# The edge stage of a graph layer with the segment sums taken one batch later and ScalarE's flushes first in its batch

## The chip, the cores and the metric

The kernel runs on one core of a Trainium2 chip. The metric is the device time of one execution in microseconds. Before the change the median of three runs is 1261.84 us (1260.83 to 1264.86).

## The reference, cut to what matters

The whole kernel computes one layer on 3125 nodes with 256 features: a layer norm, a graph attention over 53125 sorted edges, a linear-attention mix, and a mixture of eight experts. The change touches only the graph attention (8 heads of 32):

```python
scores = jnp.einsum('ehd,ehd->eh', k[src], q[dst]) * COEF
smax   = jax.ops.segment_max(scores, dst, num_segments=N)
ex     = jnp.exp(scores - smax[dst])
denom  = jax.ops.segment_sum(ex, dst, num_segments=N)
probs  = ex / jnp.maximum(denom[dst], 1e-20)
message = jax.ops.segment_sum(v[src] * probs[:, :, None], dst, num_segments=N)
```

## The kernel before, in words

**Stages.** `project_stage` computes keys, values and queries and builds tables from the edge list. `edge_stage` is the graph attention. `sublayer_stage` projects its result, and `expert_stage` is the mixture of experts.

**How the edges are tiled.** The edges are sorted by destination. A *step* is up to 128 edges whose destinations lie in one tile of 128 nodes (25 tiles). There are 440 steps (`STEPS`), four steps make a *batch* (`BS`, 110 batches), four batches make a *chunk* of 16 steps (`CH`, 28 chunks, the last one half full). Each engine runs one loop over the time steps `first` = 0, 1, 2, ... (`over`, line 831), written out in full and not as a hardware loop; `ph` is `first` modulo 4. The engines are tied by semaphores alone.

**What happens to a batch.** At time `first` the keys and values of batch `first` have been gathered by GpSimd (line 864, one indirect DMA for each step, issued once the batch eight earlier is weighted). TensorE has expanded its queries (`expand`, line 1157): a one-hot matrix of the step times the tile's queries, in three bf16 parts, 12 matmuls a batch, into `ps_q`. VectorE multiplies keys with queries (`multiply`, line 1094), sums over the heads (`score`, line 1102), and makes the one-hot rows of the batch two later (`one_hot`, line 1009).

**Softmax, once a chunk.** At `ph` 0 TensorE transposes the finished chunk's scores (`turn_scores`, line 1167), VectorE runs segment maxima over them (`sweep`, `run_rows`), TensorE carries the results back to columns (`turn_ends`, `carry_columns`, lines 1173 to 1185). At `ph` 1 VectorE subtracts the maxima (`shift`), ScalarE takes the exponential (`take_exp`, line 950), TensorE turns it back (`turn_back`, line 1195) and spreads the rise of the running maximum (`spread_rise`, line 1191), and ScalarE copies the probabilities out (`take_probs`, line 958) and computes the factor by which earlier sums have to be rescaled (`take_factor`, line 923).

**Weighting and summing.** Six batches behind (`LAG` = 6, `g = first - LAG`) VectorE multiplies the values of batch `g` with their probabilities (`weight`, line 1030), ScalarE puts the probabilities themselves beside them (`take_sums`, line 933) and copies the transposed one-hot matrices from PSUM (`take_hot`, line 929; TensorE transposes them in `turn_hot`, line 1203). TensorE then adds the weighted rows into an accumulator in PSUM (`add_up`, line 1210), one matmul of 128x264 in fp32 a step. Three PSUM banks take turns as accumulators, one for each tile of nodes. With each step ScalarE copies a bank out to SBUF (`flush`, line 939) and zeroes it (`clear`, line 944): where a tile of nodes is finished, that is its result, in the other steps the copy goes to a spare place. So there are 440 flushes and 440 clears, each a ScalarE operation of 128x264. Once a chunk VectorE rescales the open accumulator in place (`rescale`, line 1023).

**What sets the order.** The semaphore `flushed` counts flushes and clears, `summed` counts sums. The sum of step k waits for the clear of two steps before; the flush that goes with step k waits until the step before it is summed. TensorE's order at time `first`: scores turned (`ph` 0), then the four sums with the turn of the next hot matrices between the second and the third, then softmax work of `ph` 1, the queries of batch `first + 1`, and the carried columns (`ph` 0). The queries of the next batch wait until `ps_q` has been multiplied. ScalarE's order: rise (`ph` 1), flush and clear of two steps with the exponential between them (`ph` 1), the hot copy, flush and clear of the other two, probabilities and factor (`ph` 1), the column sums.

**Register tables.** Which bank and which tile a step uses is data. `load_table` (line 751) loads such values into registers, 16 at a time (lines 757 and 758). TensorE and ScalarE each load 32 at every eighth time step, at its start (lines 1276 and 970).

## Time and profile before

| | |
|---|---|
| median of three runs | 1261.84 us |
| the profiled execution | 1262.87 us |
| its span, first to last instruction | 1261.1 us |
| TensorE matmul, busy | 965.0 us, 77% |
| TensorE weight load, busy | 730.6 us, 58% |
| VectorE, busy | 777.5 us, 62% |
| ScalarE, busy | 629.2 us, 50% |
| GpSimd, busy | 611.1 us, 48% |
| mean granted clock of TensorE | 0.89 of full speed |

Busy time is what an engine spends on instructions, not counting waits and register work. In the rows below a row of the timeline has the start, the duration, the engine, the line in the kernel, the operation and its operands (written <- read), how many were merged (x2), and in brackets the idle time before it with what ended it. PE is TensorE, PEld its weight load, DVE is VectorE, ACT is ScalarE, POOL is GpSimd. One fp32 sum shows as two matmuls. A granted clock of 1.00 is 2.4 GHz, 0.50 is 1.2 GHz.

### The profile page before, as it was taken

The page shows a single profiled execution, that of the slowest core. Times are in us where ns is not written, and L with a number is a line of the kernel's source. Part 1 is how long each engine was busy: PE and PEld are TensorE (multiplying, and loading weights), DVE is VectorE, ACT ScalarE, POOL GpSimd, SP SyncE. Part 2 cuts the span into 40 slices and gives each one's busy share as a digit, 9 for nine tenths or more (in the row PEclk, how much of TensorE's full clock was granted, in tenths as well). Part 3 has the DMA queues.
Part 4 walks back from the last instruction along what each step waited for, and adds up shares of the span by engine and source line. Part 5 has one row for each costly group of instructions (what it writes and reads, how often), then busy time and mean ns, then how long its engine had stood idle before and what let it go on. Part 6 is the DMA issues. An engine that isn't in the chain of part 4 may idle for free. (4 is left out here: it accounts for less than half of the span.)

```text
span 1261.1 us, 21746 instructions
## 1 busy us (share of the span) xinstructions
PE 965.0 (77%) x5417; PEld 730.6 (58%) x5417; DVE 777.5 (62%) x1478; ACT 629.2 (50%) x1586; POOL 611.1 (48%) x639
## 2 busy tenths in 40 slices
PE   4979477887868777778777788786798409999996
PEld 3757345555645555555455555554587407778885
DVE  4535246867777777667686686773354305767775
ACT  1312115666656666566566665666311105666553
POOL 4422366667567676575576666740222160322232
PEclk9999789989999898899898898996896558999998
DMA  6352776666567666575666666740335122343430
GB/s 216 141 125 111 234 220 189 201 175 202 162 205 199 173 198 201 168 203 167 194 195 177 189 203 171 203 121 1 118 93 179 24 100 81 103 124 114 136 77 2
DMA packets 90853, 192.27 MB, mean 152 GB/s; under 512 B 18100, under 2 KB 46393, under 8 KB 90750
## 3 DMA queue, kind: packets, MB, share of 16 engines
q0 software_dynamic: 41200, 120.02, 34.4%
q1 hardware_dynamic: 47268, 68.63, 17.3%
q10 hardware_dynamic: 2282, 2.37, 0.6%
q8 instruction: 49, 0.80, 0.3%
q14 instruction: 54, 0.44, 0.1%
HBM read 166.08 MB, written 28.66 MB: 154 GB/s over the span
## 5 line engine op out<-in xcount | busy, mean ns | idle before, releaser
L864 POOL DMA_INDIRECT kv<-kv_tab,index x440 | 457.2, 1039 | 243.0 <-issue 125.2
L1210 PE MATMUL ps_acc<-weighted,hot 128*128 128x264 f32 x880 | 317.0, 475 | 117.3 <-DVE weighted L1030 64.7
L1210 PEld LDWEIGHTS ps_acc<-weighted,hot 128*128 128x128 f32 x880 | 166.6, 219 | 187.3 <-issue 169.0
L939 ACT ACTIVATE accq<-ps_acc x441 | 171.3, 388 | 200.7 <-PE ps_acc L1210 117.7
L1157 PE MATMUL ps_q<-accq,hotT 128*128 x1320 | 182.9, 287 | 22.4 <-DVE none L1139 18.2
L944 ACT ACTIVATE ps_acc<-none 128x264 f32 x440 | 173.5, 394 | 51.3
L1157 PEld LDWEIGHTS ps_q<-accq,hotT 128*128 128x128 bf16 x1320 | 133.8, 102 | 75.2 <-issue 29.7
L1094 DVE TENSOR_TENSOR prod<-kv,ps_q 128x1024 f32<-128x1024 f32 x110 | 133.6, 1215 | 45.9 <-PE ps_q L1157 39.9
L1030 DVE TENSOR_TENSOR weighted<-kv,probs 128x1024 f32<-128x1024 f32 x110 | 133.3, 1213 | 3.6 <-PE ps_acc L1210 3.6
L1102 DVE TENSOR_REDUCE scores<-prod 128x32 f32<-128x1024 f32 x110 | 133.3, 1212 | 3.0
L1619 POOL DMA_INDIRECT out_dram<-yb,token x32 | 51.1, 1597 | 169.6 <-DVE yb L1813 169.6
L1875 PE MATMUL ps_y<-w_hi,hid_hi 128*128 128x256 f32 x256 | 73.2, 286 | 0.2 <-DVE w_lo L1773 0.2
L1875 PE MATMUL ps_y<-w_hi,hid_lo 128*128 128x256 f32 x256 | 72.4, 283 | 0.0
L1875 PE MATMUL ps_y<-w_lo,hid_hi 128*128 128x256 f32 x256 | 72.0, 281 | 0.0
L701 PE MATMUL ps_qkv<-w_part,xnT_now 128*128 128x384 f32 x300 | 69.7, 369 | 0.0
L1779 DVE TENSOR_TENSOR hid_lo<-hid,hid_hi 128x512 fp32r<-128x512 f32 x64 | 43.5, 688 | 36.2 <-ACT hid_hi L1660 36.1
L929 ACT ACTIVATE hot<-ps_hot 128x512 f32<-128x512 bf16 x110 | 64.1, 583 | 3.3
L1875 PE MATMUL ps_h<-xbT_hi,w_hi 128*128 128x490 f32 x128 | 53.6, 419 | 13.7 <-ACT hid_hi L1660 11.1
L1389 POOL TENSOR_TENSOR msg<-accq,rden 128x256 f32<-128x256 f32 x25 | 16.4, 661 | 87.3 <-DVE rden L1366 49.9
L1047 DVE TENSOR_TENSOR_SCAN fwd<-pen,ps_acc 128x128 f32<-128x128 bf16 x28 | 11.8, 421 | 74.4 <-PE ps_acc L1167 74.4
L701 PEld LDWEIGHTS ps_qkv<-w_part,xnT_now 128*128 128x128 f32 x300 | 53.7, 201 | 4.6 <-issue 4.6
L1203 PEld LDWEIGHTS ps_hot<-ident,hotT 128*128 128x128 bf16 x440 | 39.4, 111 | 23.3 <-issue 7.6
(293 smaller groups left out, 1581.0 us busy)
## 6 DMA issues: line engine op xcount, KB each, us to landing
w_raw<-in_L_ffn_w_dram SPq DMA_DIRECT2D x16, 1024.0 KB, 5.3
rel_wide<-rel_rows SPq DMA_DIRECT2D x28, 512.0 KB, 5.4
kv<-kv_tab,index POOLq DMA_INDIRECT x440, 3.7
xnT_rows<-xnT_now SPq DMA_DIRECT2D x25, 256.0 KB, 2.3
kv_tab<-kv SPq DMA_DIRECT2D x25, 256.0 KB, 2.0
xT<-xnT_rows SPq DMA_DIRECT2D x25, 256.0 KB, 2.6
x_buf<-kv SPq DMA_DIRECT2D x8, 520.0 KB, 8.2
xb<-x_buf SPq DMA_DIRECT2D x8, 520.0 KB, 4.7
```

Source lines behind the costliest of these rows:

```text
L701: pe.matmul(ps_qkv[:, n % 2, a, 0:W3], xnT_now[:, n % 3, x_part * KD + k, :], w_parts[w_part][:, k, a * W3:(a + 1) * W3], start=(x_part + ...
L864: pool.indirect_dma_start(kv[:, BS * g % RING + m, :], None, kv_tab, bass.IndirectOffsetOnAxis(ap=index[:, g // BC % 2, column:column + 1] ...
L929: act.activation(hot[:, g % 2, :], turned_hot, ACT.Copy).then_inc(hot_ready, 1)
L939: act.activation(t["acc"][:, tile, :], ps_acc[:, bank, 0:W], ACT.Copy).then_inc(flushed, 1)
L944: act.activation(ps_acc[:, bank, 0:W], none[:, :], ACT.Copy).then_inc(flushed, 1)
L1030: dve.tensor_tensor(weighted[:, g % 2, :, :].rearrange("p s (h c) -> p s h c", c=DH + 1)[:, :, :, 0:DH], values(ring(g)), probs[:, g // BC ...
L1094: dve.tensor_tensor(by_head(prod[:, :, :]), keys(ring(g)), by_head(ps_q[:, :, :]), ALU.mult)\
L1102: dve.tensor_reduce(scores[:, g // BC % 2, g % BC * BS * H:(g % BC + 1) * BS * H] .rearrange("p (s h) -> p s h", h=H), by_head(prod[:, :, ...
L1157: last = pe.matmul(ps_q[:, m, :], hotT[:, g % BODY, m * P:(m + 1) * P], t["q3"][:, bass.ds((steps[m] >> 2) + part * D, D)], start=(part == ...
L1210: pe.matmul(ps_acc[:, bass.ds(bank, 1), 0:W], hot[:, g % 2, m * P:(m + 1) * P], weighted[:, g % 2, m, :], start=False, stop=True, skip_gro ...
L1619: pool.indirect_dma_start(out, bass.IndirectOffsetOnAxis(ap=token[:, j, q:q + 1], axis=0), yb[:, j, q, :], None, bounds_check=N - 1, oob_i ...
L1875: last = pe.matmul(out_ps, a, b, start=(n == 0), stop=(n == len(passes) - 1))
```

## The change

The sums are taken seven batches behind (`SUM` = `LAG` + 1) where they were taken six behind; the weighting stays at six. All counts of semaphores that go with the sums, flushes and clears are shifted by a batch, and the loops run one time step longer. The rescale is done one time step later, at `ph` 3, and waits for a clear as well. ScalarE does its four flushes and clears first, then exponential, probabilities and factor, then the hot copy and the column sums. TensorE carries the columns before it expands the next queries. Both load their register tables 16 values at a time, every fourth time step: TensorE at `ph` 3 between its sums and the queries, ScalarE at the end of its batch at `ph` 2. `LAPS` was used by an assertion only, and the branches on `at.i` belong to a loop form that isn't in use.

```diff
--- before.py
+++ after.py
@@ -22,6 +22,7 @@
 RING = 32
 BODY = RING // BS
 LAG = 6
+SUM = LAG + 1
 BANKS = 3
 ROUND = 1.5 * 2.0 ** 23
 PACK = 12
@@ -167,7 +168,7 @@
             t["csel"] = sb("csel", [P, CH])
             t["hsel"] = sb("hsel", [P, z.H])
             t["hselT"] = sb("hselT", [z.H, P])
-            t["node_bank"] = sb("node_bank", [1, z.SPAD + BS * (LAG + 1)], I32)
+            t["node_bank"] = sb("node_bank", [1, z.SPAD + BS * (SUM + 1)], I32)
             t["done_tile"] = sb("done_tile", [1, z.SPAD], I32)
             t["chunk_banks"] = sb("chunk_banks", [1, 3], I32)
             t["gram"] = sb("gram", [P, KD, D + 1])
@@ -603,7 +604,7 @@
                     dve.scalar_tensor_tensor(out=t["done_tile"][:, :], in0=at_first[:, :], scalar=4.0, in1=old[:, :],
                                              op0=ALU.mult, op1=ALU.add)
                     dve.tensor_scalar(row0_at[:, :], row0[:, :], -1.0, None, ALU.add).then_inc(scale_rows, 1)
-                    behind = t["node_bank"][:, BS * (LAG + 1):BS * (LAG + 1) + z.STEPS]
+                    behind = t["node_bank"][:, BS * (SUM + 1):BS * (SUM + 1) + z.STEPS]
                     c.add(dve.tensor_reduce(words[:, :], packed[:, :, :], AX.X, ALU.add))
                     back = t["bwd_pen"][:, :].rearrange("h (j c) -> h j c", c=CH)[:, :, ::-1]
                     dve.tensor_scalar(t["fwd_pen"][:, :], through[:, 0, :], 1.0, BIG, ALU.subtract, ALU.mult)
@@ -767,10 +768,9 @@
 
     D, H, KD, NB, NP, CJ, DH, W = z.D, z.H, z.KD, z.NB, z.NP, z.CJ, z.DH, z.W
     COEF = 1.0 / DH ** 0.5
-    BATCHES, TIMES = z.BATCHES, z.BATCHES + LAG
+    BATCHES, TIMES = z.BATCHES, z.BATCHES + SUM
     BC = CH // BS
-    LAPS = BATCHES // BODY - 3
-    assert BC == 4 and BODY == 2 * BC and LAG == 6 and LAPS > 0
+    assert BC == 4 and BODY == 2 * BC and LAG == 6
     with ExitStack() as st:
         sb, ps, sem = allocators(nc, st)
         kv = t["kv"]
@@ -963,31 +963,30 @@
                     g = first - LAG
                     if first in mixes and at.i is None:
                         mixes[first]()
-                    if first == LAG:
+                    if first == SUM:
                         act.wait_ge(banks_clear, 1)
-                    if first >= BODY and first % BODY == 0 or first == LAG:
-                        count = BS * min(BODY - first % BODY, TIMES - first)
-                        tables["tile"] = [None] * (BS * (first % BODY)) + load_table(
-                            act, f"old_tile{first}", t["done_tile"], at.batch(BS, -BS * LAG), count, 4 * NP - 1)
                     if ph == 1 and first > BC:
                         take_rise(at)
-                    for m in range(BS):
-                        if m == 2 and 0 <= g + 1 < BATCHES:
-                            take_hot(at.later(1), g + 1)
-                        if g >= 0:
-                            if g or m:
-                                act.wait_ge(summed, at.batch(BS, m - BS * LAG))
-                            tile = tables["tile"][first % BODY * BS + m]
+                    if first >= SUM:
+                        tiles = tables["tile"]
+                        for m in range(BS):
+                            if first > SUM or m:
+                                act.wait_ge(summed, at.batch(BS, m - BS * SUM))
+                            tile = tiles[(first - SUM) % BC * BS + m]
                             bank = bass.ds(act.snap(tile & 3), 1)
-                            flush(at.batch(2 * BS, 2 * (m - BS * LAG) + 3), bank, bass.ds(tile >> 2, 1))
-                            clear(at.batch(2 * BS, 2 * (m - BS * LAG) + 4), bank)
-                        if ph == 1 and first > BC and m == 1:
-                            take_exp(at)
+                            flush(at.batch(2 * BS, 2 * (m - BS * SUM) + 3), bank, bass.ds(tile >> 2, 1))
+                            clear(at.batch(2 * BS, 2 * (m - BS * SUM) + 4), bank)
                     if ph == 1 and first > BC:
+                        take_exp(at)
                         take_probs(at)
                         take_factor(at)
                     if 0 <= g + 1 < BATCHES:
+                        take_hot(at.later(1), g + 1)
                         take_sums(at.later(1), g + 1)
+                    if (first + 1 - SUM) % BC == 0 and first + 1 >= SUM and first + 1 < TIMES:
+                        count = BS * min(BC, TIMES - first - 1)
+                        tables["tile"] = load_table(act, f"old_tile{first}", t["done_tile"],
+                                                    at.batch(BS, BS - BS * SUM), count, 4 * NP - 1)
 
                 over(act, body)
                 act.wait_ge(summed, z.STEPS)
@@ -1011,14 +1010,13 @@
 
                 def rescale(at, words):
                     chunk = at.first // BC - 1
-                    if at.i is not None:
-                        bank = (words[(chunk - 1) % 2] >> (at.i * 2 + (chunk - 1) // 2 * 2)) & 3
-                    elif chunk <= 2 * PACK:
+                    if chunk <= 2 * PACK:
                         bank = (words[(chunk - 1) % 2] >> ((chunk - 1) // 2 * 2)) & 3
                     else:
                         bank = (words[2] >> ((chunk - 1 - 2 * PACK) * 2)) & 3
                     dve.wait_ge(factor_ready, at.chunk())
-                    dve.wait_ge(summed, at.batch(BS, -BS * LAG))
+                    dve.wait_ge(summed, at.batch(BS, -BS * SUM))
+                    dve.wait_ge(flushed, at.batch(2 * BS, 1 - 2 * BS * SUM))
                     acc = ps_acc[:, bass.ds(bank, 1), 0:W].rearrange("p a (h c) -> p (a h) c", h=H)
                     dve.tensor_tensor(acc, acc, factor[:, :].unsqueeze(2).to_broadcast([P, H, DH + 1]), ALU.mult)\
                         .then_inc(scaled, 1)
@@ -1106,17 +1104,18 @@
                 def body(at):
                     first, ph = at.first, at.first % BC
                     chunk, g = first // BC, first - LAG
-                    if ph == 2 and g >= BC:
+                    if (first - SUM) % BC == 0 and first - SUM >= BC:
                         rescale(at, words)
-                    if g >= 0:
+                    if 0 <= g < BATCHES:
                         weight(at, g)
-                    if ph == 0 and first:
+                    softmax = ph == 0 and 0 < chunk <= CJ
+                    if softmax:
                         sweep(at)
                     if ph == 1 and first > BC:
                         shift(at)
                     if first < BATCHES:
                         multiply(at)
-                    if ph == 0 and first:
+                    if softmax:
                         run_rows(at)
                     if first < BATCHES:
                         score(at)
@@ -1205,9 +1204,9 @@
                     last.then_inc(hot_turned, 1)
 
                 def add_up(at, m, bank):
-                    g = at.first - LAG
-                    pe.wait_ge(flushed, at.batch(2 * BS, 2 * (m - BS * LAG) + 1))
-                    pe.matmul(ps_acc[:, bass.ds(bank, 1), 0:W], hot[:, g % 2, m * P:(m + 1) * P], weighted[:, g % 2, m, :],
+                    pe.wait_ge(flushed, at.batch(2 * BS, 2 * (m - BS * SUM) + 1))
+                    pe.matmul(ps_acc[:, bass.ds(bank, 1), 0:W], hot[:, (at.first - SUM) % 2, m * P:(m + 1) * P],
+                              weighted[:, (at.first - SUM) % 2, m, :],
                               start=False, stop=True, skip_group_check=True).then_inc(summed, 1)
 
                 def mix_sums():
@@ -1268,42 +1267,47 @@
 
                 mixes = (mix_gk, mix_vk, mix_fc, mix_q, clear_banks)
 
+                def load_steps(first):
+                    tables["next"] = load_table(pe, f"step{first}", t["node_bank"], BS * (first + 1),
+                                                BS * min(BC, TIMES - first), highest)
+
                 def body(at):
                     first, ph = at.first, at.first % BC
                     g = first - LAG
-                    if first % BODY == 0:
-                        count = BS * min(BODY, TIMES - first)
-                        tables["step"] = load_table(pe, f"step{first}", t["node_bank"], at.batch(BS, BS), count, highest)
-                    j = first % BODY * BS
-                    steps = tables["step"][j:j + BS]
-                    softmax = ph == 0 and first
+                    if ph == 0:
+                        tables["steps"] = tables["next"]
+                    steps = tables["steps"][ph * BS:(ph + 1) * BS]
+                    softmax = ph == 0 and 0 < first // BC <= CJ
                     if softmax:
                         turn_scores(at)
-                    if g >= 0:
-                        pe.wait_ge(weighted_ready, at.batch(1, 1 - LAG))
-                        pe.wait_ge(hot_ready, at.batch(1, 1 - LAG))
-                        pe.wait_ge(sums_ready, at.batch(1, 1 - LAG))
-                        if ph == 2 and g >= BC:
+                    if first >= SUM:
+                        pe.wait_ge(weighted_ready, at.batch(1, 1 - SUM))
+                        pe.wait_ge(hot_ready, at.batch(1, 1 - SUM))
+                        pe.wait_ge(sums_ready, at.batch(1, 1 - SUM))
+                        if (first - SUM) % BC == 0 and first - SUM >= BC:
                             pe.wait_ge(scaled, at.chunk(1, -1))
                     for m in range(BS):
-                        if g >= 0:
+                        if first >= SUM:
                             add_up(at, m, steps[m] & 3)
                         if m == 1 and 0 <= g + 1 < BATCHES:
                             turn_hot(at.later(1 - LAG))
                         if softmax and m == 1:
                             turn_ends(at)
+                    if ph == BC - 1 and first + 1 < TIMES:
+                        load_steps(first + 1)
+                    if softmax:
+                        carry_columns(at)
                     if ph == 1 and first > BC:
                         turn_back(at)
                         spread_rise(at)
                     if first + 1 < BATCHES:
                         expand(at.later(1), steps)
-                    if softmax:
-                        carry_columns(at)
-                    if first < len(mixes) and at.i is None:
+                    if first < len(mixes):
                         mixes[first]()
 
                 pe.wait_ge(started, 3)
                 expand(At(None, 0), load_table(pe, "step_first", t["node_bank"], 0, BS, highest))
+                load_steps(0)
                 mix_sums()
                 pe.sem_inc(flushed, 3)
                 over(pe, body)
```

## Rows read from the trace of the kernel before

**Rows 1.** The page's first line.
```profile
span 1261.1 us, 21746 instructions
```

**Rows 2.** Windows: from:to, length, busy of each engine, granted clock, DMA share, GB/s.
```profile
211.20:864.83 653.63, 509.72 (x2825) 355.85 (x2825) 474.36 (x744) 414.47 (x1168) 417.31 (x400) 0.90 0.63 181
226.00:229.00 3.00, 3.00 (x11) 2.02 (x11) 2.72 (x4) 2.06 (x5) 2.39 (x3) 0.50 0.42 111
783.00:786.00 3.00, 3.00 (x13) 2.05 (x14) 1.83 (x3) 2.34 (x7) 2.31 (x3) 0.57 0.63 171
```

**Rows 3.** Timeline of TensorE: scores turned, second and last of 28.
```profile
211.20 0.30 PE L1167 MATMUL ps_acc<-ident,scores 128*128 128x128 f32 x1 [3.12 <-issue]
...
864.83 0.30 PE L1167 MATMUL ps_acc<-ident,scores 128*128 128x128 f32 x1 [0.29 <-issue]
```

**Rows 4.** Waits, 250 to 800 us: who <- for whom: total, times, longest.
```profile
ACT accq L939 <- PE ps_acc L1210: 91.4, 98, 2.5
...
PE ps_acc L1210 <- DVE weighted L1030: 47.3, 21, 2.8
...
PE ps_acc L1167 <- issue: 33.2, 11, 3.1
```

**Rows 5.** Timeline of ScalarE, a batch without softmax work.
```profile
534.92 0.58 ACT L929 ACTIVATE hot<-ps_hot 128x512 f32<-128x512 bf16 x1
535.40 0.38 ACT L939 ACTIVATE accq<-ps_acc  x1
535.90 0.40 ACT L944 ACTIVATE ps_acc<-none 128x264 f32 x1
536.65 0.39 ACT L939 ACTIVATE accq<-ps_acc  x1 [0.35 <-ACT ps_acc L944]
537.15 0.39 ACT L944 ACTIVATE ps_acc<-none 128x264 f32 x1
537.49 0.24 ACT L933 ACTIVATE weighted<-probs 128x32 f32<-128x32 f32 x1
537.90 0.39 ACT L939 ACTIVATE accq<-ps_acc  x1 [0.18 <-issue]
```

**Rows 6.** The same, from column sums to flush over the rise.
```profile
542.86 0.25 ACT L933 ACTIVATE weighted<-probs 128x32 f32<-128x32 f32 x1
...
543.62 0.39 ACT L939 ACTIVATE accq<-ps_acc  x1
```

**Rows 7.** The same, exponential to column sums before the first flush.
```profile
194.49 0.31 ACT L950 ACTIVATE ex_row<-below_top 128x128 f32<-128x128 f32 x1 [5.02 <-DVE below_top L1086]
...
195.53 0.27 ACT L923 ACTIVATE factor<-ps_mixed,scale 128x8 f32<-128x8 f32 x1
195.70 0.25 ACT L933 ACTIVATE weighted<-probs 128x32 f32<-128x32 f32 x1
```

**Rows 8.** The same, over a load of 32 values.
```profile
509.44 0.24 ACT L933 ACTIVATE weighted<-probs 128x32 f32<-128x32 f32 x1
512.29 0.39 ACT L939 ACTIVATE accq<-ps_acc  x1 [2.60 <-issue]
```

**Rows 9.** Timeline, TensorE and ScalarE, clock granted in full.
```profile
547.08 1.49 PE L1157 MATMUL ps_q<-accq,hotT 128*128 x12
551.34 1.15 PE L1210 MATMUL ps_acc<-weighted,hot 128*128 128x264 f32 x4 [2.77 <-DVE weighted L1030]
...
552.35 0.39 ACT L939 ACTIVATE accq<-ps_acc  x1 [2.35 <-PE ps_acc L1210]
...
553.49 0.71 PE L1210 MATMUL ps_acc<-weighted,hot 128*128 128x264 f32 x2 [0.27 <-ACT ps_acc L944]
```

**Rows 10.** The same at the lower level.
```profile
512.86 2.12 PE L1210 MATMUL ps_acc<-weighted,hot 128*128 128x264 f32 x4 [0.22 <-ACT accq L939]
...
514.41 0.39 ACT L939 ACTIVATE accq<-ps_acc  x1 [1.22 <-PE ps_acc L1210]
...
517.47 2.40 PE L1157 MATMUL ps_q<-accq,hotT 128*128 x12
```

## The prediction

> **What bounds the kernel now.** I read the windows of the edge stage first, then its period, then who waits for whom, and last single batches in order of time.
>
> The stretch that the change touches is the edge stage. Between the first and the last steady transpose of the scores [rows 3] lie 653.6 us and 26 chunks of four batches, 25.14 us each. In that stretch TensorE is busy 509.7 us, VectorE 474.4 and ScalarE 414.5 [rows 2]: 19.6, 18.2 and 15.9 us of each 25.14. No engine is full, so the period is made of latencies and waits. The waits [rows 4] (550 us, 22 chunks) name a ring: ScalarE's copy out of a bank waits for TensorE's sums 91.4 us (4.2 a chunk), TensorE's sums wait for VectorE's weighted values 47.3 us (2.2 a chunk), and TensorE stands 3.0 us at each of 11 loads of 32 register values, one in every second chunk.
>
> ScalarE is the engine to watch although it is only 63% busy. Its 440 pairs of copy-out and zeroing can't run closer than one each 1.25 us (535.40 to 536.65 [rows 5]): the next copy-out waits for the zeroing before it and computes an address. 16 pairs are 20.0 us of the 25.14 before anything else.
>
> I call the batch number modulo 4 its phase. The chunk's softmax runs in phases 0 and 1, and its first weighting in phase 2.
>
> **Part 1, the sums one batch later.** TensorE's sums no longer wait for VectorE's product of the same batch; at phase 2 that wait is 2.77 us, and ScalarE's second copy-out stands 2.35 us behind it [rows 9]. Both should go almost wholly. The sums now are released by the zeroing of two steps before, and ScalarE and TensorE keep step. Reading the hot tile and the weighted tile a batch later costs no wait: both have two buffers, and the sums of batch g-1 are over before the hot tile g+1 is copied at the batch's end. VectorE's rescale moves from phase 2 to 3, where its factor is long there; its new wait, for a zeroing of the batch before, blocks one weighting behind it, and VectorE has 25.14 - 18.2 = 7 us a chunk to spare. The gathers are released by the same weighting in the same batch as before. The changed conditions on the last chunk cost nothing. What is late next is ScalarE's own sequence.
>
> **Part 2, ScalarE's new order.** In each batch: four pairs, then (phase 1) exponential, probabilities and factor, then the hot tile, the column sums, and in one batch of four a load of 16 registers.
> - Copy-out of the first step to zeroing of the fourth: 3 x 1.25 + 0.50 = 4.25 us [rows 5].
> - Zeroing to next operation 0.34, hot tile to the next 0.48, column sums to the next copy-out 0.15 if ScalarE's sequencer got its addresses done under the hot tile (a small operation behind another starts after 0.17 [rows 7]), 0.41 if not (537.49 to 537.90 [rows 5]). I take 0.97 for the three, since 0.48 us is more than the 0.41 that address work takes; the high end is 1.23. Before, the hot tile lay in a gap that was there anyway: zeroing to copy-out 0.75 without it.
> - Four batches: 4 x 5.22 = 20.88 us.
> - Phase 1, in front: the two rise operations make 0.76 from column sums to copy-out [rows 6] of 0.15: +0.61.
> - Phase 1, behind: exponential to factor is a round over TensorE. Where ScalarE had nothing else between, it took 1.04 (194.49 to 195.53 [rows 7]). Zeroing to exponential 0.34, then 1.04, then 0.17, in place of 0.34: +1.21. Before, that round was hidden under two pairs.
> - The load: 509.44 to 512.29 is 2.85 for 32 values, less 0.41, so 1.22 for 16 [rows 8]; it can start under the hot tile, so I take 1.0 (0.9 to 1.22).
>
> Sum: 20.88 + 0.61 + 1.21 + 1.0 = 23.7 us a chunk. If ScalarE never waited, this would be the period.
>
> **Part 3, TensorE's new order.** Two places make ScalarE wait; from the start of a batch's first sum to the second copy-out are 1.01 us (551.34 to 552.35 [rows 9]).
> - Phase 2. TensorE can't begin the queries (1.49 us, 547.08 [rows 9]) before it has turned back the exponential and spread the rise, which ends when the factor starts, F. The sums start at F + 1.42, the second copy-out at F + 2.43. Left alone ScalarE would be there at F + 0.17 + 0.48 + 0.15 + 1.25 = F + 2.05. Wait 0.4.
> - Phase 0. In phase 3 the fourth sum is released by the second zeroing, 0.39 + 0.27 after its start [rows 5, 9]: 1.25 + 0.50 + 0.66 = 2.4 after the batch's first copy-out. Then come the load of 16 (half of 3.0, 1.5 [rows 4]), queries 1.5, turn 0.4: the sums start at 5.85, the second copy-out at 6.86. ScalarE alone: 5.22 + 1.25 = 6.47. Wait 0.4.
>
> So 24.5 us at the upper clock. The columns that are carried before the queries and not behind them have the same neighbours and come to 0. The loads are as many values as before; half as long, they stand just ahead of queries.
>
> **The clock.** TensorE is granted 2.4 or 1.2 GHz. After the waits at phase 2 (2.1 to 2.8 us, nothing run in them) the lower level followed 15 times of 25, after the 3.0 us loads 12 of 13, with 3 to 7 us at half the clock; the first and the last such stretch at phase 2 are in [rows 2]. At the lower level the queries take 2.40 instead of 1.49, and first sum to second copy-out 1.55 instead of 1.01 (512.86 to 514.41 [rows 10]): 1.45 more at a place where ScalarE waits for both. The change makes two thin stretches in each chunk, right ahead of queries. In phase 1 TensorE has, after its turn of the hot tiles, two sums 1.25 apart and then nothing from about 2.9 to 5.0 us, until the exponential behind the fourth pair. In phase 3 it has the same two sums and the load, 4 us with 1 us of work. Before, the 3 us load stood in every second chunk only. From both sides: 0, or 2 x 1.45 = 2.9 a chunk and 0.9 more if the low level reaches into phase 1. I take half of 2.9, 1.45, since the stretches are as thin as those that fell 15 in 25, but the fall must hit the queries.
>
> The Trainium skill speaks against this (TensorE: Matmul & The Clock Gate, section "Loop structure matters more than you think"): copying results out of PSUM next to the matmuls does not break the warmth, a long wait for DMA does. By it this term is 0, as all waits here are on copies, and the period 24.5. The rows of phase 2, whose waits are on VectorE and not on DMA, fall in 15 of 25.
>
> **Sum.** 23.7 + 0.8 + 1.45 = 25.95 us against 25.14: +0.81 a chunk, 26 chunks: +21 us. The pipeline is one batch deeper: +5.2 us of ScalarE at the end, while at the start a batch runs without pairs; I take 0, bounds -5 and +5. The span of 1261.1 us [rows 1] becomes 1282, the profiled execution (1.8 us longer) 1284. The profiled one stood 1.0 over the median 1261.84, so 1283.
>
> **Rivals.**
> - *TensorE stays at 2.4 GHz.* No lower level in the thin stretches, as two sums lie in them: 24.5 a chunk, 26 x -0.64 = -17, 1245. For it: 10 of 25 waits without a fall. Against it: the stretches come more often and are longer. The skill's rule above gives this time.
> - *The wait only moves.* The removed waits (4.2 a chunk) come back as ScalarE's exposed softmax and small falls, 25.0 to 25.3: 1258 to 1266. It is where the first two meet.
> - *The low level holds.* Both falls in every chunk at full price and into phase 1: 23.7 + 0.8 + 2.9 + 0.9 = 28.3, +82, 1344. Against it: before, the low level ended after 3.4 to 7 us once queries ran.
> - *The waits go, and ScalarE hides more than I allow*: the phase 1 round shrinks or the load vanishes under the hot tile, with no fall: 23.5 or less, 1218 and down. Nothing in the rows shows a cover for either.
>
> The point where the sign turns is 1.5 us of waits a chunk behind ScalarE's 23.7.
>
> **How the numbers follow.** The forecast has its own range, 1268 to 1311: the low end with a clock term of 0.9 in place of 1.45, the high end with 0.41 in place of 0.15 behind the column sums (4 x 0.26 = 1.04 a chunk, 27 us). Its chance is 0.52. Upper clock: 0.25. Only moved: 0.11. Low level holds: 0.07. More hidden: 0.05. A difference under 0.3% (3.8 us) can't be told from none in this kernel. Faster: 0.25 + 0.05 + 0.03 of the third; same 0.10; slower the rest, 0.57. The range runs from the upper-clock case, 1241, to 1311.
>
> **What would show it.** In the changed trace: the wait of the sums for the weighted values gone; ScalarE from the fourth zeroing to the next copy-out 0.97 (part 2 fails at 0.75 or 1.23); exponential to factor near 1.04 with nothing between, 27 times; TensorE idle about 2 us for the exponential; ScalarE's waits only at the second copy-out of phases 0 and 2; the granted clock of the stretch under 0.90. If it is 0.95 or more, the forecast is wrong by the clock and the kernel faster. If VectorE or the gathers end a wait on the ring, it is wrong by my claim that they have room.

## The result and the profile after

The changed kernel takes 1315.33 us (1309.09 to 1320.28, four runs) against 1262.4 us before (four runs again, one more than ahead of the prediction); the ratio is 1.0415 (95% interval 1.0366 to 1.0464). It is slower by 4.2%. The forecast was slower, 1283 us, range 1241 to 1311: the direction came, the change of 4.2% is more than twice the forecast one and the time lies outside the range.

The profiled execution took 1320.28 us, span 1318.6, the slowest of the four. First the page: span and busy times.

```profile
span 1318.6 us, 21749 instructions
PE 1011.9 (77%) x5417; PEld 756.3 (57%) x5417; DVE 780.2 (59%) x1478; ACT 633.9 (48%) x1586; POOL 588.1 (45%) x639
```

The instruction counts of the engines are those of before, and VectorE and ScalarE are busy for the same time within 5 us. TensorE is busy 47 us longer on the same 5417 matmuls: more of them ran at the lower level, at a mean granted clock of 0.86 and not 0.89. The rest of what was added is waiting.

The steady part lies again between the second and the last turn of the scores; the windows answer [rows 2], the turns [rows 3].

```profile
209.88:909.66 699.78, 539.34 (x2826) 369.22 (x2825) 475.12 (x744) 418.03 (x1166) 397.22 (x402) 0.87 0.59 170
```

```profile
209.88 0.30 PE L1166 MATMUL ps_acc<-ident,scores 128*128 128x128 f32 x1
...
909.66 0.30 PE L1166 MATMUL ps_acc<-ident,scores 128*128 128x128 f32 x1 [0.90 <-issue]
```

699.8 us for 26 chunks are 26.92 us each, against 25.14: the stretch grew by 46.2 of the 57.5 us that the span grew. The granted clock is 0.87 against 0.90. In windows of half a microsecond between 230 and 860 us the lower level comes 45 times in 23 chunks, 163 us in all, where before it was 26 times in 25 chunks, 115 us: two in each chunk and no longer one.

The waits of the same 550 us as [rows 4] (20 chunks here):

```profile
ACT accq L939 <- PE ps_acc L1208: 103.9, 82, 2.2
...
PE ps_acc L1208 <- ACT ps_acc L944: 64.5, 111, 1.5
...
PE ps_acc L1194 <- ACT ex_row L950: 37.0, 20, 2.0
...
PE ps_q L1156 <- issue: 23.4, 20, 1.3
```

The wait of the sums for VectorE's weighted values, 47.3 us before, is gone. TensorE's sums wait for ScalarE's zeroing instead. Two waits are new, 20 times in 20 chunks: TensorE's turn for the exponential (1.85 us each) and the queries for the register load (1.2 us each). ScalarE still waits for the sums, 103.9 us, more than before in fewer chunks.

ScalarE from the end of phase 1 of one chunk to phase 0 of the next, as [rows 5 to 7]:

```profile
518.05 0.39 ACT L944 ACTIVATE ps_acc<-none 128x264 f32 x1
518.38 0.29 ACT L950 ACTIVATE ex_row<-below_top 128x128 f32<-128x128 f32 x1
519.09 0.28 ACT L958 ACTIVATE probs<-ps_acc 128x128 f32<-128x128 f32 x1 [0.42 <-PE ps_acc L1194]
519.55 0.27 ACT L923 ACTIVATE factor<-ps_mixed,scale 128x8 f32<-128x8 f32 x1 [0.18 <-PE ps_mixed L1190]
519.72 0.59 ACT L929 ACTIVATE hot<-ps_hot 128x512 f32<-128x512 bf16 x1
520.20 0.26 ACT L933 ACTIVATE weighted<-probs 128x32 f32<-128x32 f32 x1
520.32 0.39 ACT L939 ACTIVATE accq<-ps_acc  x1
520.82 0.39 ACT L944 ACTIVATE ps_acc<-none 128x264 f32 x1
523.15 0.39 ACT L939 ACTIVATE accq<-ps_acc  x1 [1.94 <-PE ps_acc L1208]
...
528.07 0.39 ACT L939 ACTIVATE accq<-ps_acc  x1 [0.83 <-PE ps_acc L1208]
...
532.34 0.39 ACT L944 ACTIVATE ps_acc<-none 128x264 f32 x1
...
533.27 0.38 ACT L939 ACTIVATE accq<-ps_acc  x1
...
536.22 0.39 ACT L939 ACTIVATE accq<-ps_acc  x1 [2.06 <-PE ps_acc L1208]
```

Two second copy-outs have a wait: at phase 2, 523.15, where 520.32 + 1.25 = 521.57 would have been possible, 1.6 us; at phase 0, 536.22, where 533.27 + 1.25 = 534.52 would have been, 1.7 us. In the mean of the 23 chunks between 209 and 860 us these two waits are 1.4 and 1.8 us, 3.2 together. The 0.83 at 528.07 is ScalarE's own register load, which stands just before that copy-out. In the rest of the row no idle time is over 0.42 us. TensorE in the same time:

```profile
515.97 0.71 PE L1208 MATMUL ps_acc<-weighted,hot 128*128 128x264 f32 x2 [0.63 <-ACT ps_acc L944]
518.72 0.33 PE L1194 MATMUL ps_acc<-ident,ex_row 128*128 128x128 f32 x1 [2.05 <-ACT ex_row L950]
518.99 0.53 PE L1190 MATMUL ps_mixed<-rises,ones 8*128 8x8 f32 x2
519.45 2.74 PE L1156 MATMUL ps_q<-accq,hotT 128*128 x12
521.98 1.31 PE L1208 MATMUL ps_acc<-weighted,hot 128*128 128x264 f32 x4
...
529.20 0.71 PE L1208 MATMUL ps_acc<-weighted,hot 128*128 128x264 f32 x2 [1.23 <-ACT ps_acc L944]
530.46 0.71 PE L1208 MATMUL ps_acc<-weighted,hot 128*128 128x264 f32 x2 [0.55 <-ACT ps_acc L944]
532.32 2.50 PE L1156 MATMUL ps_q<-accq,hotT 128*128 x12 [1.16 <-issue]
534.61 0.42 PE L1166 MATMUL ps_acc<-ident,scores 128*128 128x128 f32 x1
534.83 1.71 PE L1208 MATMUL ps_acc<-weighted,hot 128*128 128x264 f32 x4
```

Both sets of queries take 2.5 to 2.7 us, not 1.49 [rows 9]: they come right behind the two thin stretches, at the lower level, and ScalarE's second copy-out waits for the sums behind them.

Of the other 11.3 us of the span 2.1 are the head and the tail of the edge stage. The last 9.3 (rounded) lie behind it, where the code is the same. From the last copy-out to the end the profile has 379.9 us after and 370.6 before. The 40 us after the edge stage, changed kernel first, kernel before second (two fences, columns as in [rows 2]):

```profile
939.00:979.00 40.00, 35.71 (x174) 31.15 (x175) 15.47 (x35) 5.96 (x16) 9.02 (x13) 0.62 0.35 113
```

```profile
890.00:930.00 40.00, 34.94 (x232) 30.57 (x232) 18.99 (x47) 8.17 (x21) 11.50 (x17) 0.87 0.48 139
```

TensorE is equally busy, and does 174 matmuls in place of 232: the sublayer stage begins at the lower level in both profiles, and stays there for some 31 us after and 11 us before.

### The profile page after: what moved, and what is told of

Same layout as the page of the kernel before. It is cut to its first block and busy times, and to the rows that moved or that the text cites. A ratio compares the mean times of both kernels' runs of the same rounds, so it can differ in the third digit from the quotient of the medians.

```text
span 1318.6 us, 21749 instructions
## 1 busy us (share of the span) xinstructions
PE 1011.9 (77%) x5417; PEld 756.3 (57%) x5417; DVE 780.2 (59%) x1478; ACT 633.9 (48%) x1586; POOL 588.1 (45%) x639
## 5 line engine op out<-in xcount | busy, mean ns | idle before, releaser
L864 POOL DMA_INDIRECT kv<-kv_tab,index x440 | 434.5, 988 | 305.7 <-DVE weighted L1028 173.9
L1208 PE MATMUL ps_acc<-weighted,hot 128*128 128x264 f32 x880 | 301.7, 453 | 87.3 <-ACT ps_acc L944 85.1
L1156 PE MATMUL ps_q<-accq,hotT 128*128 x1320 | 223.1, 334 | 52.3 <-issue 29.1
L1208 PEld LDWEIGHTS ps_acc<-weighted,hot 128*128 128x128 f32 x880 | 163.7, 218 | 164.0 <-issue 147.9
L1156 PEld LDWEIGHTS ps_q<-accq,hotT 128*128 128x128 bf16 x1320 | 146.5, 114 | 111.1 <-issue 65.6
L1783 DVE TENSOR_TENSOR hid_lo<-hid,hid_hi 128x512 fp32r<-128x512 f32 x64 | 43.5, 689 | 36.6 <-ACT hid_hi L1664 36.5
L1662 ACT ACTIVATE hid<-ps_h,b1T 128x489 f32<-128x489 f32 x64 | 43.5, 680 | 14.5 <-PE ps_h L1879 13.5
```

Of the source, the lines that this page charges most:

```text
L864: pool.indirect_dma_start(kv[:, BS * g % RING + m, :], None, kv_tab, bass.IndirectOffsetOnAxis(ap=index[:, g // BC % 2, column:column + 1] ...
L1156: last = pe.matmul(ps_q[:, m, :], hotT[:, g % BODY, m * P:(m + 1) * P], t["q3"][:, bass.ds((steps[m] >> 2) + part * D, D)], start=(part == ...
L1208: pe.matmul(ps_acc[:, bass.ds(bank, 1), 0:W], hot[:, (at.first - SUM) % 2, m * P:(m + 1) * P], weighted[:, (at.first - SUM) % 2, m, :], st ...
L1662: act.activation(hid[:, f % 2, 0:CAP], ps_h[:, f % 2, 0:CAP], ACT.Relu, bias=bias)\
```

## The experiments

My theory after the result: (1) ScalarE's own row is the period that was forecast, 23.7 us; (2) the exponential behind four pairs exposes its round over TensorE, and makes a thin stretch whose lower level costs the wait at phase 2; (3) the load just ahead of the queries costs the wait at phase 0; (4) the later sums by themselves do no harm. The rivals: the clock is only a symptom, or the later sums are the loss. The period below is (last turn of the scores - second turn) / 26 in each profile, and the last column is from the last copy-out to the end, both in one profiled execution of each kernel. Each ratio is to executions of the kernel before taken beside it, with medians from 1262.0 to 1266.6 us.

| kernel | median us | ratio to before (95%) | us a chunk | behind, us |
|---|---|---|---|---|
| before | 1262 | | 25.14 | 370.6 |
| changed | 1315.3 | 1.0415 (1.0366 to 1.0464) | 26.92 | 379.9 |
| a_fill | 1282.1 | 1.0131 (1.0068 to 1.0193) | 25.60 | 378.3 |
| a_fill1 | 1288.3 | 1.0154 (1.0079 to 1.0229) | 25.90 | 375.9 |
| a_exp_early | 1243.6 | 0.9843 (0.9794 to 0.9892) | 24.44 | 371.0 |
| a_load_under | 1273.1 | 1.0084 (1.0046 to 1.0122) | 25.46 | 370.8 |
| a_both | 1210.3 | 0.9586 (0.9506 to 0.9667) | 23.06 | 379.9 |
| b_exp_late | 1280.4 | 1.0114 (1.0084 to 1.0143) | 25.78 | 371.0 |
| b_load_under | 1211.0 | 0.9554 (0.9484 to 0.9623) | 23.18 | 373.4 |
| a_three | 1198.9 | 0.9477 (0.9384 to 0.9570) | 22.52 | 379.8 |
| a_lag_only | 1236.1 | 0.9812 (0.9768 to 0.9856) | 24.08 | 370.5 |
| a_warm | 1307.3 | 1.0357 (1.0310 to 1.0404) | 26.79 | 369.4 |
| a_three_warm | 1193.9 | 0.9477 (0.9434 to 0.9520) | 22.61 | 370.5 |
| b_load_warm | 1209.3 | 0.9596 (0.9554 to 0.9638) | 23.31 | 368.8 |

Names with a_ start from the changed kernel, those with b_ from the one before.

**a_exp_early: the exponential back between the pairs.**

```diff
                             clear(at.batch(2 * BS, 2 * (m - BS * SUM) + 4), bank)
+                            if ph == 1 and m == 1:
+                                take_exp(at)
                     if ph == 1 and first > BC:
-                        take_exp(at)
+                        if first < SUM:
+                            take_exp(at)
                         take_probs(at)
```

> The changed kernel with one thing put back: the exponential behind the second pair of phase 1, as before the change. Theory (the exponential behind four pairs exposes a round over TensorE, 1.2 us, and makes a thin stretch of TensorE whose low level costs the 1.6 us wait at phase 2): 27.1 - 1.0 - 1.6 = 24.5 us a chunk, about 1248 us. Rival (the load ahead of the queries is what lowers the clock everywhere): the wait at phase 2 stays and only 1.0 goes, about 1290 us.

Measured 1243.6 us, 24.44 a chunk, where the theory had 1248 and 24.5. One line put back turns 4.2% slower into 1.6% faster. ScalarE's row:

```profile
510.45 0.29 ACT L950 ACTIVATE ex_row<-below_top 128x128 f32<-128x128 f32 x1
...
512.96 0.26 ACT L958 ACTIVATE probs<-ps_acc 128x128 f32<-128x128 f32 x1
513.12 0.26 ACT L923 ACTIVATE factor<-ps_mixed,scale 128x8 f32<-128x8 f32 x1
...
520.03 0.39 ACT L939 ACTIVATE accq<-ps_acc  x1 [0.82 <-PE ps_acc L1211]
...
528.20 0.39 ACT L939 ACTIVATE accq<-ps_acc  x1 [2.06 <-PE ps_acc L1211]
```

Probabilities and factor follow at once, 0.16 apart, and the next wait in the row, at 520.03, is only the load; the second copy-out of phase 2 has none. The one of phase 0 (528.20) is as it was. Of the 2.5 us a chunk 1.0 are the exposed round (fourth copy-out of phase 1 to first of phase 2, mean 2.77 in the changed kernel and 1.74 here) and 1.4 the wait at phase 2.

**a_load_under: TensorE's load between the second and the third sum of phase 3.**

```diff
                         if softmax and m == 1:
                             turn_ends(at)
+                        if m == 1 and ph == BC - 1 and first + 1 < TIMES:
+                            load_steps(first + 1)
-                    if ph == BC - 1 and first + 1 < TIMES:
-                        load_steps(first + 1)
```

> The changed kernel with TensorE's register load in phase 3 moved from behind the fourth sum to between the second and the third, where TensorE stands 1.2 us for a zeroing. Theory (the load just ahead of the queries costs the 1.7 us wait at phase 0): 27.1 - 1.7 = 25.4 us a chunk, about 1272 us. Rival (the wait at phase 0 is from the low clock level alone, which the two spaced sums bring anyway): 0.9 a chunk at most, about 1292 us.

Measured 1273.1 us (nine runs, 1266.9 to 1281.5; the profiled one is the fastest), 25.46 a chunk: the theory's figures. The queries now start behind the fourth sum (530.99 to 531.54):

```profile
529.74 0.71 PE L1208 MATMUL ps_acc<-weighted,hot 128*128 128x264 f32 x2 [1.24 <-ACT ps_acc L944]
530.99 0.71 PE L1208 MATMUL ps_acc<-weighted,hot 128*128 128x264 f32 x2 [0.54 <-ACT ps_acc L944]
531.54 1.58 PE L1156 MATMUL ps_q<-accq,hotT 128*128 x12
```

TensorE stands 1.24 us for the zeroing with the load in this place and 1.23 without it (529.20 above), so the load costs nothing there. In 11 of 25 chunks the lower level still reached the queries, and the wait at phase 0 was 0.3 to 0.5 us in these; in the other 14 there was none.

**a_both: both edits.**

> Both edits in one: exponential behind the second pair, load between the second and third sum. Theory (what is left is ScalarE's own row): 22.8 us a chunk, about 1205 us, and faster than the kernel before the change. Rival (the sum a batch later is itself the loss): not under 1262 us.

Measured 1210.3 us, 23.06 a chunk (22.8 expected), granted clock 0.96 in the window from 250 to 800 us. It is 4.1% faster than before the change. The rival that the later sums are the loss falls. The gains of the two edits add up: 2.48 + 1.46 = 3.94 us a chunk, and together they gave 3.86; by the medians, 71.7 + 42.3 = 114 us and 105.

**a_fill and a_fill1: useless work in TensorE's thin stretches.** Nothing of the result is changed; the products are overwritten.

```diff
+                    if ph in (1, 3) and SUM <= first < BATCHES:      # a_fill1: ph == 1
+                        pe.wait_ge(prod_done, at.batch(1, 1))
+                        for m in range(3 * BS):
+                            pe.matmul(ps_q[:, m % BS, :], hotT[:, first % BODY, m % BS * P:(m % BS + 1) * P],
+                                      hotT[:, first % BODY, 0:D], start=True, stop=True)
                     if ph == BC - 1 and first + 1 < TIMES:
```

> The changed kernel with 12 useless matmuls (hot rows times themselves, into the query banks before these are overwritten) added to TensorE behind the fourth sum in phases 1 and 3, where it stands idle. Theory (the low clock level, entered in these two thin stretches of every chunk, costs 2.4 us a chunk): the low level mostly goes, the chunk falls from 26.9-27.1 to about 24.7 us and the time to about 1255 us, although TensorE does more. Rival (ScalarE's longer sequence sets the period and the clock is only a symptom): 1310 or more, and the added work makes it slower still.

> The changed kernel with the 12 useless matmuls in phase 1 only. With them in both phases the wait at phase 2 fell from 1.6 to 0.75 us, while in phase 3 they pushed the queries 1.6 us back and the wait at phase 0 stayed. Theory (the low level of phase 1's stretch is worth 0.85 us a chunk by itself): about 1293 us. Rival (the phase 3 matmuls brought part of the gain, by keeping the clock up into phases 0 and 1): 1310 us.

a_fill gave 1282.1 us: between the two theories. Its rows show why. In phase 1 (first two) the filler is over when the exponential comes and the queries behind it take 1.71 us; in phase 3 of this chunk (last two) the filler itself runs into the lower level, takes 2.63, and the queries start 5.9 us behind the batch's first copy-out, 1.6 later than without it:

```profile
523.98 1.47 PE L1299 MATMUL ps_q<-hotT 128*128 128x256 bf16 x12
...
526.58 1.71 PE L1156 MATMUL ps_q<-accq,hotT 128*128 x12
...
537.79 2.63 PE L1299 MATMUL ps_q<-hotT 128*128 128x256 bf16 x12
540.25 1.47 PE L1156 MATMUL ps_q<-accq,hotT 128*128 x12
```

a_fill1, in phase 1 alone, gave 25.90 a chunk and a ratio of 1.0154 against 1.0415: 27 us back by doing 12 matmuls more in each chunk. That shows that the lower level at phase 2 is a cause and not a symptom: 26.92 - 25.90 = 1.0 us a chunk (0.85 expected).

It also shows how much of the waits the lower level is not. First the second copy-out of phase 2, then the one of phase 0 in a chunk in which the queries behind the load escaped the lower level (from the fourth sum on), and last the windows from the queries to the second copy-out in both places, where the granted clock reads 1.00:

```profile
533.35 0.39 ACT L939 ACTIVATE accq<-ps_acc  x1
...
535.21 0.39 ACT L939 ACTIVATE accq<-ps_acc  x1 [0.97 <-PE ps_acc L1208]
```

```profile
439.05 0.71 PE L1208 MATMUL ps_acc<-weighted,hot 128*128 128x264 f32 x2 [0.55 <-ACT ps_acc L944]
440.90 1.91 PE L1156 MATMUL ps_q<-accq,hotT 128*128 x12 [1.15 <-issue]
...
441.86 0.38 ACT L939 ACTIVATE accq<-ps_acc  x1
...
444.10 0.39 ACT L939 ACTIVATE accq<-ps_acc  x1 [1.35 <-PE ps_acc L1208]
```

```profile
532.48:535.21 2.73, 2.55 (x18) 1.86 (x18) 2.38 (x2) 1.61 (x6) 0.62 (x1) 1.00 0.80 284
440.90:444.10 3.20, 3.08 (x18) 2.07 (x19) 1.29 (x6) 1.70 (x5) 2.59 (x3) 1.00 0.69 206
```

At phase 2 the wait is 535.21 - 533.35 - 1.25 = 0.6 us here, and 0.67 in the mean of the 24 chunks, all of which read 1.00. At phase 0 it is 444.10 - 441.86 - 1.25 = 1.0 here and 0.9 in the mean of the three chunks that read 1.00; in a_fill, with the filler ahead of the load, 14 chunks of 25 have 0.9 to 1.1 there. The changed kernel agrees: two of its 23 chunks read 1.00 at phase 2, with waits of 0.6 and 0.7. So of the 3.2 us of waits some 1.6 remain at the upper level, and some 1.6 are the lower level's: 0.7 at phase 2 and 0.9 at phase 0.

**b_exp_late: the kernel before, with the exponential behind the four pairs.**

```diff
-                        if ph == 1 and first > BC and m == 1:
-                            take_exp(at)
                     if ph == 1 and first > BC:
+                        take_exp(at)
                         take_probs(at)
```

> The kernel before the change with one part of it alone: the exponential of phase 1 behind all four pairs and not behind the second. The sums stay where they were. Theory (the round exponential, turn, probabilities over TensorE is exposed whatever the lag of the sums): the probabilities come 0.9 to 1.2 us later, the weighting of phase 2 behind them, and TensorE's thin stretch grows: +1.2 to +2.5 us a chunk, 1295 to 1325 us. Rival (the cost comes only together with the later sums): 1262 us.

Measured 1280.4 us, +0.64 us a chunk: slower, but by half of the least that I expected, and not the rival's zero. The mean steps between copy-outs in the two profiles take it apart. The exposed round is paid here as well: from the fourth copy-out of phase 1 to the first of phase 2 the step grew from 1.48 to 2.39 us, 0.9. Some 0.4 came back in the steps of phase 1, mostly in the one that had held the exponential. The step to the second copy-out of phase 2, in which ScalarE stood for the sums before too (2.35 us [rows 9]), grew by 0.24 only, from 3.01 to 3.25. In the changed kernel this wait is made anew by the move, 1.4 us, beside 1.0 for the round, so the same move costs 2.5 us a chunk there.

**b_load_under: the kernel before, with the loads alone changed.** The tables of 16 values as in the change, TensorE's load at the place of a_load_under, ScalarE's at the end of phase 1.

> The kernel before the change with the register loads alone changed: 16 values a chunk, TensorE's between the second and the third sum of phase 3, ScalarE's at the end of phase 1, where it waits for the weighted values anyway. Theory: the stretch of 3.0 us in every second chunk goes with its low clock level, about 1.5 us a chunk, 1222 us. Rival (the sums a batch later are needed to make use of that): 1250 us or more.

Measured 1211.0 us, 23.18 a chunk, 11 us better than expected. The rival falls: without any later sum this part gives 4.5%. That is as much as a_both has (0.9554 and 0.9586, intervals that overlap): the 4.1% there are not shown to come from the later sums, and the loads alone would give them.

**a_three: a third hot tile, and the hot copy back between the pairs.** With both edits of a_both.

```diff
-        hot = sb("hot", [P, 2, BS * P])
+        hot = sb("hot", [P, 3, BS * P])
...
                     for m in range(BS):
+                        if m == 2 and 0 <= g + 1 < BATCHES:
+                            take_hot(at.later(1), g + 1)
```

> The changed kernel with the load between the second and third sum, the exponential behind the second pair and, with a third buffer for the hot tile, the hot copy back between the second and the third pair. Theory (what bounds the kernel with both edits, 23.1 us a chunk, is ScalarE's own row, in which the hot copy behind the pairs costs 0.2 us a batch): 22.2 us a chunk, about 1188 us. Rival (TensorE or VectorE bound it by now): 1205 to 1210 us, as with two buffers.

Measured 1198.9 us, 22.52 a chunk: 0.54 less than a_both, 0.3 more than expected. The hot copy behind the pairs does cost, but less than the forecast's 0.97 against 0.75, 4 x 0.22 = 0.88, said.

**a_lag_only: the later sums, with ScalarE's old order and the load on the path.** a_three, third hot tile included, with the load back behind the fourth sum.

> The changed kernel with ScalarE's old order (hot copy and exponential between the pairs, third hot tile) and everything else as changed, TensorE's load behind the fourth sum too. Theory (the later sums alone help, what hurt was the order on ScalarE and the load's place): three hot tiles with the load under the sums has 22.5 us a chunk; the load on the path costs 1.5 and its low level up to 1.0: 24.0 to 25.0, 1237 to 1263 us. Rival (the later sums need the flushes first): over 1290 us.

Measured 1236.1 us, 24.08 a chunk: at the lower edge of what the theory gave (1237, 24.0). The later sums and the shorter loads, placed as in the change, are worth 1.9% when ScalarE keeps its old order and the hot tile has a third buffer.

**a_warm, a_three_warm, b_load_warm: 36 useless matmuls ahead of the sublayer stage.**

```diff
+                for _ in range(36):
+                    pe.matmul(ps_T[:, 0, 0:P], t["ident16"][:, :], t["ident16"][:, :], start=True, stop=True)
                 pe.wait_ge(w_low, 2)
```

> The changed kernel with 36 useless matmuls of 128x128 bf16 in the 5.8 us in which TensorE waits at the start of the sublayer stage. That stage and the next, whose code is the same in all kernels here, took 379.9 us behind the last flush in the profiled run of the changed kernel and 370.6 before. Theory (the stage starts at the low clock level, and it lasted 31 us there against 11 before): about 371 us behind the last flush in every run, 1307 us. Rival (dense work at the low level doesn't raise it, the lead-in makes no difference): 380 us remain in part of the runs, 1315 us.

> The version with three hot tiles, load between the sums and exponential behind the second pair (1198.9 us), with the same 36 matmuls at the start of the sublayer stage. Theory: 9 us less behind the last flush where that was 379.8, so 1189 us. Rival: 1198 us.

> The kernel before the change with the loads moved (1211.0 us) and the same 36 matmuls. It stood at 373.4 us behind the last flush, so 1208 us. Beside the version with three hot tiles it shows what the sums a batch later are worth when the loads are out of the way: 0.66 us a chunk by the two periods (23.18 and 22.52), 17 us, or none if the difference was chance.

In the profiled executions the stages behind took 369.4, 370.5 and 368.8 us, against 379.9, 379.8 and 373.4 without. (Four other kernels here had 370 to 371 without it as well, so how long the lower level lasts there varies; whether by kernel or by execution, one profile of each doesn't say.) The window that read 0.62 reads in a_warm:

```profile
937.00:977.00 40.00, 38.90 (x283) 34.63 (x284) 19.91 (x49) 7.78 (x21) 12.11 (x18) 0.92 0.46 146
```

So the 9 us of the span that grew behind the edge stage were a lower level that held on in the next stage. That they can be had back is shown in the profiles and only weakly in the times: 1307.3, 1193.9 and 1209.3 us (1307, 1189 and 1208 expected) are 8.0, 5.0 and 1.7 us under the same kernels without the matmuls, but as ratios (1.0357, 0.9477 and 0.9596 against 1.0415, 0.9477 and 0.9554) none has moved beyond the intervals. b_load_warm (0.9596) and a_three_warm (0.9477), run together, differ by 1.2%, with intervals that do not touch: that is what later sums with a third hot tile add once the loads are out of the way, 15 us, as the two periods (23.31 and 22.61, times 26 is 18 us) say. a_three_warm has the lowest median, 1193.9 us; its ratio, 5.2% under before, is that of a_three.

## Why the prediction was wrong

**Part 1 came.** The wait for the weighted values went, VectorE and the gathers ended nothing on the ring, and the rescale's new wait (15.4 us in 550) shows in no wait of TensorE or ScalarE.

**Part 2 came.** Of the 26.92 us a chunk the two waits take 3.2; the 23.7 that remain are the sum of ScalarE's row. Term by term: the tail of a batch 0.93 (532.34 to 533.27) for 0.97; exponential to factor 1.17 (518.38 to 519.55) for 1.04, and 1.03 in a_fill1, where TensorE is at the upper level; zeroing to the next copy-out with the whole round 2.27 (518.05 to 520.32) for 2.18; ScalarE's load 0.9 for 1.0 (copy-out at 528.07, 1.09 us behind column sums at 526.98, less 0.15).

**Part 3 came in place and mechanism, and its sizes are the step that failed.** ScalarE waits at exactly the two second copy-outs named. But the sum puts 0.4 + 0.4 there at the upper level, and a_fill1 shows 0.67 + 0.9 = 1.6 where the granted clock is 1.00. At phase 0 the forecast starts the load when the fourth sum starts, 1.5 us before the queries; the fourth sum's own 0.55 us (530.99 to 531.54 in a_load_under) comes ahead of the load, and from fourth sum to queries are 1.86 us (530.46 to 532.32). The rest is the queries: in a_fill1, at a clock of 1.00, the sums began 1.67 us behind the factor's start at phase 2 (1.42 in the forecast), and 2.1 us behind the queries' start at phase 0 (1.9). The 12 matmuls of the queries took 1.7 to 1.8 us to the next operation there; inside a full row the same 12 take 1.32 (446.86 to 448.18). Why they are slower in these two places no run shows. This step is 0.8 of the 0.97 us a chunk by which the sum is short.

**The clock term came near, by two errors that cancel.** I took half of 2 x 1.45; the waits of 3.2 less the 1.6 of the upper level leave 1.6, so the term was short by 0.15 only. But the lower level did not come half of the time: the stretch from the queries to the second copy-out reads under 1.00 in 21 of 23 chunks at phase 2 and in all 23 at phase 0. And it cost 0.7 and 0.9 us there, not 1.45: the first two sums took 1.17 and 1.34 us to the copy-out where the full price has 1.55, so the level had often risen again by then. That the two errors met is luck. The prediction took the stretches to be "as thin" as the old ones; by its own lengths (4 us with 1 us of work) they have 3 us of idle time where the old waits had 2.1 to 2.8. That this is why the level fell nearly always is not shown. Taking one stretch away takes its falls away: between 230 and 835 us a_exp_early has 23 in 25 chunks.

**What the sum left out.** Step by step: 26 x 0.97 = 25 us of the 36.6 us between the forecast span (1282) and the measured one are the period, 21 of them Part 3's sizes and 4 the clock term. The sum stopped at the end of the edge stage and took the rest as fixed: 9.3 us came from the lower level in the sublayer stage, 2.1 from head and tail, which were inside their bounds.

**The rivals.** TensorE did not stay at 2.4 GHz. "The low level holds" had the falls right, both in nearly every chunk, but a price of 2.9 + 0.9 where 1.6 was measured. By the measured waits the upper level alone would have given 23.7 + 1.6 = 25.3 us a chunk (an estimate), and not the rival's 24.5: no gain either. The section "Loop structure matters more than you think" of the Trainium skill's page TensorE: Matmul & The Clock Gate says that copies out of PSUM beside the matmuls do not break the warmth. It does not carry over to this ring, where TensorE stands for ScalarE's zeroing and exponential and for its own register load: a clock of 0.87, against 0.97 (window from 250 to 800 us) in a_three with the same copies and neither the exponential nor the load ahead of the queries.

## What to carry to other kernels

When a dependency is relaxed by one batch, read what the other engine's order does with the slack: here the later sums were worth 1.2% at best, with a third hot tile and the loads out of the way, and one operation moved behind four others (the exponential) cost 2.5 us a chunk, by an exposed round trip and by a wait for the engine that had stood for it, half of which was that engine's lower clock. Put register loads where the sequencer waits for something anyway, never between a released wait and the work that others wait for. When you add up the path of an engine that others wait for, put in its own last operation, and take its pace behind the wait from a row of just that place. Expect a thin stretch ahead of critical matmuls to bring the lower clock nearly every time, and follow the clock across the stage's end.

## What the runs showed of the hardware

- Work added to an engine that is idle for others made the kernel faster: 12 matmuls of 128x256 in each chunk took the period from 26.92 to 25.90 us and the ratio from 1.0415 to 1.0154.
- The same twelve bf16 matmuls with their weight loads took 1.32 us to the next operation inside a full row and 1.77 us where TensorE had just waited for the exponential, both at a granted clock of 1.00 (a_fill1).
- TensorE that enters a stage at 1.2 GHz can stay there through dense fp32 work: 31 us in the changed kernel, busy 35.7 of 40 us, against 11 us in the profile of before on the same code; with 3.8 us of bf16 matmuls ahead of it the window read 0.92 and 0.91 (a_warm, a_three_warm) where it had read 0.62.
- A load of 16 register values is free where TensorE waits for a semaphore anyway (1.24 us of wait with it, 1.23 without); in front of the queries it held TensorE for 1.3 us and cost 1.5 us a chunk. Shorter loads in such places, on TensorE and ScalarE, gave 4.5% with nothing else changed (b_load_under).
